# A vision tower on eight cores: broadcast rows, query sums, norm work and convolution taps are moved between engines

### What does this kernel compute?

```python
h = conv3x3_depthwise(x) + conv_b                 # x: (4, 64, 64, 64)
y = gelu(h @ proj_w.T + proj_b)                   # 256 features a token
h = y * rsqrt(mean(y * y) + 1e-4) * norm_w        # (4, 4096, 256)

x1 = layernorm(h)                                 # attention, 16 heads of 16
q, k, v = heads(x1 @ Wq + bq), heads(x1 @ Wk + bk), heads(x1 @ Wv + bv)
q, k = softmax(q, axis=-1), softmax(k, axis=-1)   # over the 16 of a head
d_inv = 1 / (q * k.sum(tokens)).sum(-1)
h = h + ((q @ (k.T @ v)) * d_inv + q) @ Wo + bo

x2 = layernorm(layernorm(h)) * ln1_g + ln1_b     # feed-forward part
u = layernorm(gelu(x2 @ ternary(w1).T + b1)) * ln2_g + ln2_b   # 1024 hidden
out = h + u @ ternary(w2).T + b2
```

### What does the change do?

The row of norm weights and the "last row" of weights, before loaded as copies for all 128 partitions (128 KB and 384 KB), are loaded as single rows by ScalarE's queue; TensorE multiplies them with a column of ones, and ScalarE copies the product to all partitions. The loads of `bo` and `b2` become one. The sums of the queries' softmax come out of the attention product as 8 more columns for each half of the heads; the query is transposed and multiplied before it is normalised, and GpSimd normalises it afterwards, only for the residual. Two of the four `norm_z` of each group go from ScalarE to VectorE. Four taps of blocks 2 to 4 are on TensorE in place of three. The order on all engines is written anew; among other things `compare`, `under` and `ternary` (the ternary weights) stand later on VectorE.

```diff
-PE_TAPS = (0, 9, 3, 3, 3)
+PE_TAPS = (0, 9, 4, 4, 4)
-NORM_Z = "AAAA"
+NORM_Z = "AADD"
-    CC = P + HH
+    CC = P + 2 * HH
...
+        last_row, norm_row = over1[0:1, 4 * D:7 * D], over1[0:1, 7 * D:8 * D]
-        rden = sb("rden", [P, T, KH, HH])
+        rden = sb("rden", [P, 2, T, KH, HH])
...
                 load_x(1)
-                load(norm_bc, broadcast(0), "norm_in")
                 load_x(2)
                 load(wqk_n, wqk_in, "wqk_in")
-                load(w_last, last_in.to_broadcast([P, 3 * D]), "wqk_in")
                 load_x(3)
...
-                load(bo_bc, broadcast(1), "bo_in")
-                load(b2_bc, broadcast(2), "b2_in")
+                load(bc[:, 1:3, :].rearrange("p k d -> p (k d)"), bc_in[:, D:3 * D].to_broadcast([P, 2 * D]), "bo_in")
...
+                def spread_rows(k, free, count):
+                    pe.wait_ge(S["row_done"], 1)
+                    pe.wait_ge(S["norm_in"], 32)
+                    need(pe, S[free], count)
+                    if k == 0:
+                        mm(psX[0][:, 0:D], one_row[:], norm_row, start=True, stop=True, skip_group_check=True)
+                        ins = mm(psX[0][:, D:2 * D], one_row[:], last_row[:, 2 * D:3 * D], start=False, stop=True, skip_group_check=True)
+                    else:
+                        ins = mm(psK[0][:], one_row[:], last_row[:, 0:2 * D], start=True, stop=True)
+                    ins.then_inc(S["spread_rows_done"], 1)
...
                 def transpose_q(m, h, free, count):
                     if h == 0:
-                        pe.wait_ge(S["q_done"], 2 * m + 2)
+                        pe.wait_ge(S["exp_done"], GA + m + 1)
...
                 def load_columns():
                     act.dma_start(cols[:], cols_in).then_inc(S["cols_in"], 16)
+                    act.dma_start(norm_row, bc_in[:, 0:D]).then_inc(S["norm_in"], 16)
+                    act.dma_start(last_row, last_in).then_inc(S["norm_in"], 16)
...
+                def take_rows(k):
+                    act.wait_ge(S["spread_rows_done"], k + 1)
+                    if k == 0:
+                        fn(norm_bc, psX[0][:, 0:D], ACT.Copy).then_inc(S["rows_spread"], 1)
+                        fn(w_last[:, 2 * D:3 * D], psX[0][:, D:2 * D], ACT.Copy).then_inc(S["rows_spread"], 1)
+                    else:
+                        fn(w_last[:, 0:2 * D], psK[0][:], ACT.Copy).then_inc(S["rows_spread"], 1)
...
+                def normalise_q(m, j):
+                    pool.wait_ge(S["rden_done"], T * m + 2 * j + 2)
+                    pool.wait_ge(S["qT_done"], 2 * m + 2)
+                    e = q_all[:, T * m + 2 * j:T * m + 2 * j + 2, :].rearrange("p t (n d) -> p t n d", d=HD)
+                    r = rden[:, 1, 2 * j:2 * j + 2, :, :].rearrange("p t h n -> p t (h n)").unsqueeze(3).to_broadcast([P, 2, NH, HD])
+                    tt(e, e, r, ALU.mult).then_inc(S["q_done"], 1)
...
                     for h in range(KH):
-                        ins = ts(kv[:, h, P:CC], mask[:].rearrange("p (n d) -> p n d", d=HD)[:, :, 0], m_sb[:, h, D - 1:D], None, ALU.mult)
+                        nc.vector.tensor_copy(kv[:, h, P + HH:CC], mask[:].rearrange("p (n d) -> p n d", d=HD)[:, :, 0])
+                        ins = ts(kv[:, h, P:P + HH], mask[:].rearrange("p (n d) -> p n d", d=HD)[:, :, 0], m_sb[:, h, D - 1:D], None, ALU.mult)
...
-                    nc.vector.reciprocal(rden[:, t, :, :], ps[:, :, P:CC]).then_inc(S["rden_done"], 1)
+                    need(dve, S["q_done"], 2 * (m - 1) + t // 2 + 1)
+                    nc.vector.reciprocal(rden[:, :, t, :, :], ps[:, :, P:CC].rearrange("p h (k n) -> p k h n", k=2)).then_inc(S["rden_done"], 1)
```

More of the change, by code:

```diff
@@ L588, in _ @@
[L588 to L596, removed]
+                transpose_q(2, 1, "yT_out", 2)
+                spread_folds("num_done", 8)
@@ L597, in _ @@
+                attend(2, 0, "num_done", 7)
+                transpose_y(1, 0, "qT_out", 5)
+                transpose_y(1, 1, "qT_out", 6)
+                attend(2, 1, "folded", 1)
+                logits(11, 1, "num_done", 10)
+                transpose_x2(0, 0, "yT_out", 3)
+                transpose_x2(0, 1, "yT_out", 4)
+                output_product(1, 0, "num_done", 9)
+                output_product(1, 1, "shift_done", 24)
                 up(0, 0)
-                output_product(1, 1, "shift_done", 24)
+                attend(2, 2, "h2_done", 3)
@@ L608, in _ @@
+                attend(3, 0, "num_done", 11)
+                transpose_y(2, 1, "qT_out", 8)
                 up(0, 4)
                 up(0, 5)
-                transpose_g(0, 2, "glo_done", 1)
+                attend(3, 1, "num_done", 12)
+                transpose_g(0, 0, "yT_out", 5)
+                transpose_g(0, 1, "yT_out", 6)
+                up(0, 6)
+                output_product(2, 0, "num_done", 13)
+                transpose_x2(1, 0, "glo_done", 1)
                 down(0, 0)
+                transpose_x2(1, 1, "glo_done", 2)
@@ L612, in _ @@
+                output_product(2, 1, "num_done", 14)
+                up(0, 7)
+                transpose_g(0, 2, "x2lo_done", 3)
                 down(0, 1)
-                up(0, 6)
-                transpose_y(2, 0, "glo_done", 3)
-                transpose_y(2, 1, "glo_done", 2)
+                up(1, 0)
+                transpose_g(0, 3, "x2lo_done", 4)
+                attend(3, 2, "h2_done", 5)
+                up(1, 1)
                 down(0, 2)
-                up(0, 7)
-                transpose_x2(1, 0, "yT_out", 5)
@@ L893, in _ @@
                 square_y(4, 1)
+                take_xT(1, 1)
+                norm_z(2, 0)
+                norm_z(2, 1)
+                gelu_y(5, 0)
+                square_y(5, 0)
+                take_xT(2, 0)
+                gelu_y(5, 1)
+                square_y(5, 1)
+                exps(0)
+                take_xT(2, 1)
+                exps(1)
                 norm_z(3, 0)
                 norm_z(3, 1)
-                norm_z(3, 2)
-                norm_z(3, 3)
-                take_xT(2, 0)
-                gelu_y(5, 0)
-                take_xT(2, 1)
-                gelu_y(5, 1)
-                exps(0)
-                square_y(5, 0)
-                square_y(5, 1)
-                exps(1)
+                gelu_y(6, 0)
                 take_xT(3, 0)
-                gelu_y(6, 0)
+                take_xT(3, 1)
                 gelu_y(6, 1)
@@ L947, in _ @@
                 exps(8)
-                exps(9)
                 take_qT(0, 0)
@@ L965, in _ @@
                 gelu_g(0, 1)
-                square_g(0, 0)
+                take_qT(3, 0)
+                take_qT(3, 1)
                 gelu_g(0, 2)
                 gelu_g(0, 3)
-                high_g(0, 0)
-                square_g(0, 1)
-                high_g(0, 1)
-                gelu_g(0, 4)
-                high_g(0, 2)
-                gelu_g(0, 5)
-                square_g(0, 2)
-                square_g(0, 3)
                 take_yT(2, 0)
                 take_yT(2, 1)
+                square_g(0, 0)
+                gelu_g(0, 4)
+                gelu_g(0, 5)
+                high_g(0, 0)
+                high_g(0, 1)
+                square_g(0, 1)
+                square_g(0, 2)
                 gelu_g(0, 6)
+                high_x2(1, 0)
+                square_g(0, 3)
+                high_x2(1, 1)
                 square_g(0, 4)
                 square_g(0, 5)
-                high_x2(1, 0)
-                high_x2(1, 1)
+                gelu_g(0, 7)
+                high_g(0, 2)
                 square_g(0, 6)
-                gelu_g(0, 7)
+                square_g(0, 7)
                 high_g(0, 3)
-                square_g(0, 7)
-                take_qT(3, 0)
                 gelu_g(1, 0)
-                take_qT(3, 1)
                 gelu_g(1, 1)
+                square_g(1, 0)
                 high_g(0, 4)
-                square_g(1, 0)
                 high_g(0, 5)
+                square_g(1, 1)
                 gelu_g(1, 2)
@@ L1003, in _ @@
                 high_g(1, 1)
+                square_g(1, 3)
+                square_g(1, 4)
+                take_yT(3, 0)
+                take_yT(3, 1)
                 gelu_g(1, 5)
-                take_yT(3, 0)
-                square_g(1, 3)
-                take_yT(3, 1)
                 gelu_g(1, 6)
+                high_x2(2, 0)
+                square_g(1, 5)
+                square_g(1, 6)
+                gelu_g(1, 7)
+                high_x2(2, 1)
+                square_g(1, 7)
                 high_g(1, 2)
-                square_g(1, 4)
@@ L1355, in _ @@
                 norm_h2(1, 3)
-                normalise(11, 0)
-                normalise(11, 1)
+                weigh_h(7)
+                normalise_q(3, 0)
+                add_q(3, 0)
                 add_sums(0)
-                add_q(3, 0)
+                power_h2(2)
                 means_g(0)
-                add_q(3, 1)
-                power_h2(2)
```

(195 more changed lines are left out.)

538 lines of the change are left out of this document (233 added, 305 removed).

### What does the profiler show before the change?

The page is one execution under the profiler, slowest core; times in us unless marked ns, Lnnn a source line. Parts: engine busy times, 40 slices in busy tenths (PEclk is TensorE's granted clock), DMA queues, the critical chain, the costliest instruction groups (busy, mean ns, idle before and its releaser), DMA issues. The chain is left out here.

```text
span 235.8 us, 4292 instructions; the slowest of 8 cores (233.0 to 235.8 us)
## 1 busy us (share of the span) xinstructions
PE 210.7 (89%) x1438; PEld 162.0 (69%) x1438; DVE 200.1 (85%) x408; ACT 150.5 (64%) x349; POOL 142.4 (60%) x197
## 2 busy tenths in 40 slices
PE   7994598696799999999999999999998999999990
PEld 5641256375677888888887776778876877777780
DVE  2737979997999999998878998996999897986675
ACT  4345467979898766111233138788876889889850
POOL 5359945586769986797996781783239146244030
PEclk9997759799999999999999999999999999999997
DMA  6899200000000000000000000000000200020014
GB/s 133 137 248 337 122 3 4 0 0 3 0 0 3 1 1 3 0 0 3 0 0 0 3 0 1 3 1 0 3 1 0 92 1 3 0 90 3 0 44 136
DMA packets 4536, 8.13 MB, mean 34 GB/s; under 512 B 545, under 2 KB 3106, under 8 KB 4258
## 3 DMA queue, kind: packets, MB, share of 16 engines
q1 hardware_dynamic: 4368, 7.84, 11.7%
q10 hardware_dynamic: 146, 0.02, 0.0%
HBM read 5.75 MB, written 2.10 MB: 33 GB/s over the span
## 5 line engine op out<-in xcount | busy, mean ns | idle before, releaser
L460 PE MATMUL psP<-w1T,xs 128*128 128x512 f16 x128 | 32.3, 379 | 0.5 <-DVE xs L1603 0.5
L349 PE MATMUL psM<-xs,e_keys 128*128 128x256 f32 x128 | 29.8, 382 | 1.2 <-POOL e_keys L1134 1.2
L1608 DVE SCALAR_TENSOR_TENSOR e_keys<-psX,g2c,xs 128x512 f16<-128x512 f32 x32 | 23.5, 742 | 8.6 <-ACT xs L832 8.6
L478 PE MATMUL psM<-w2T,xs 128*128 128x256 f16 x128 | 29.3, 273 | 0.0
L478 PE MATMUL psM<-w2T,e_keys 128*128 128x256 f16 x128 | 29.3, 272 | 0.0
L349 PEld LDWEIGHTS psM<-xs,e_keys 128*128 128x128 f32 x128 | 23.4, 190 | 5.1 <-POOL e_keys L1134 2.2
L340 PE MATMUL psK<-wqk_hi,xT_hi 128*128 128x256 f16 x96 | 26.2, 273 | 0.7 <-DVE xT_lo L1463 0.7
L832 ACT ACTIVATE xs<-psX,g2c 128x512 f16<-128x512 f32 x32 | 21.5, 685 | 7.9 <-PE psX L468 7.1
L340 PE MATMUL psK<-wqk_lo,xT_hi 128*128 128x256 f16 x96 | 26.2, 273 | 0.0
L340 PE MATMUL psK<-wqk_hi,xT_lo 128*128 128x256 f16 x96 | 26.2, 273 | 0.0
L819 ACT ACTIVATE late<-psP,gelu_scale 128x512 f32<-128x512 f32 x32 | 22.0, 687 | 3.9 <-PE psP L460 3.2
(11 more groups left out here) (167 smaller groups left out, 556.4 us busy)
## 6 DMA issues: line engine op xcount, KB each, us to landing
late<-in_w SPq DMA_DIRECT2D x2, 1024.0 KB, 11.8
out<-y SPq DMA_DIRECT2D x6, 256.0 KB, 2.2
xpad<-in_x SPq DMA_DIRECT2D x3, 264.0 KB, 9.8
late<-in_wqk SPq DMA_DIRECT2D x1, 512.0 KB, 10.8
b_bc<-in_b SPq DMA_DIRECT2D x1, 512.0 KB, 11.5
out<-y SPq DMA_DIRECT2D x4, 128.0 KB, 1.9
bc<-in_bc SPq DMA_DIRECT2D x3, 128.0 KB, 11.7
late<-in_last SPq DMA_DIRECT2D x1, 384.0 KB, 13.5
```

Of the source, the lines that this page charges most:

```text
L349: ins = mm(psM[0][:, h * D:(h + 1) * D], e_keys[:, a % ER, t, h * P:(h + 1) * P], xs[:, a % XR, t, :], start=(a == 0 and t == 0 and h == 0 ...
L460: ins = mm(psP[s % 2][:], xa[:, h, t * P:(t + 1) * P], w1T[:, h, n], start=False, stop=(k == len(parts) - 1), skip_group_check=True)
L478: ins = mm(psM[t // 2][:, (t % 2) * D:(t % 2 + 1) * D], ga[:, c % HB, t * P:(t + 1) * P], w2T[:, c, :], start=(c == 0 and t % 2 == 0 and g ...
L1608: stt(g_lo[:, c % HB, :], psX[c % 2][:], g2c[:, c:c + 1], g_hi[:, c % HB, :], ALU.mult, ALU.subtract).then_inc(S["glo_done"], 1)
```

### What were the times without the change?

| | |
|---|---|
| time, median of 3 runs | 237.47 us (236.85 to 237.81) |
| the profiled execution: its time / span of its slowest core | 237.49 us / 235.8 us |
| spans of the 8 cores | 233.0 to 235.8 us |
| granted TensorE clock, mean of a core | 0.964 to 0.974 |
| busy: PE / DVE / ACT / POOL | 210.7 / 200.1 / 150.5 / 142.4 us |

### What happened to the run time?

Change in run time: +1.5%.

The changed kernel takes 241.94 us (median of 5 runs, 239.70 to 245.39) against 237.47 us for the kernel before (236.67 to 237.81). Two of the five runs, the profiled one among them, belong to a slower state of the chip and are left out of the ratio, which is 1.0153, with a 95% interval of 1.0111 to 1.0195: slower by about 3.6 us.

A forecast was written before the change was run, and what follows sets the result against it. TensorE is full from 70 us, so only the front pays, held by x's last part and VectorE. Half of 3 plus 4 us, counted as 3.5 to 4, less 0.5 us for attention, gives 234.2 us, range 230.5 to 237.7.

The forecast's parts named there:

- The queries' sums count for nothing: Later stage: query sums and reciprocals leave VectorE, but the ternary work takes their place, so nothing was counted.
- The front gains 3.5 to 4 us, carried to the end: Front: half of the 7 us from earlier start and VectorE relief reaches the end, as TensorE is full from 70 us.
- An earlier x, 3 us: Front: 512 KB fewer loads ahead of the last part of x let TensorE start 3 us earlier.
- the 512 KB: Loads dropped ahead of the last part of x; at 99 to 191 GB/s worth 2.7 to 5 us, 3 counted.
- About 4 us of relief on VectorE: Front: VectorE loses three taps (3.0 us) and some 7 us of ternary work, gains 16 normalisations (5.6 us).
- A tap on TensorE, 0.81 us: TensorE gains three taps of 0.81 us and the spreading, 3 us in all, mostly in its idle time.
- The loads: Front: the loads lose 512 KB ahead of the last part of x, of which 3 us were counted.
- The strongest way to the other side, late ternary weights on a full VectorE, 239 us: Before the feed-forward part: ternary weights come late, TensorE waits 5 us more, giving 239 us; chance of slower 0.10.

### Why was the prediction wrong?

Forecast was 234.2 us and faster; measured were 241.94 us and a ratio of 1.0153. The main cause is that the queries' normalisation now stands on GpSimd between the attention product and the transposes of its result, y. With GpSimd's multiplications of the queries left out for 15 of 16 heads (and the projection's bias row loaded earlier), the kernel took 237.19 us in place of 239.88 us, ratios to the kernel before of 0.9946 and 1.0083. With the sums in the attention product as the only change to the old kernel, it took 242.86 us against 238.08 us, ratio 1.0191, and 239.63 us without the multiplications, ratio 1.0058. Both pairs put the multiplications at 1.3 to 1.4%, about 3.2 us.

Below, w2T stands for the ternary weights of the second feed-forward product, and M for the product of the keys; M's transposes and the last product of the feed-forward part are two marks in the work of TensorE.

- **The queries' sums count for nothing: the step that failed.** The step looked at VectorE's busy time, from which sums and reciprocals go. It did not ask when GpSimd can now multiply. Before, the queries were normalised ahead of the attention product; after, each half block needs the reciprocals of that product first, and then 1.06 us of multiplication and 1.27 us of addition in series. For block 0 the four instructions ran from 119.69 to 126.63 us, since one multiplication took 3.11 us, and TensorE waited 3.19 us. From M to the last product core 0 takes 115.3 us, before 111.9 us. On that way TensorE waited 3.2 us for GpSimd (before 0.7 us) and 2.0 us for VectorE (before 2.3 us): the wait that grew is the one for GpSimd.
- **A second loss, not seen: the clock in that stage.** TensorE's clock falls to half for a short stretch on some cores: with the bias row first, core 0 was granted 0.50 from 128 to 130 us. A core with the fall (0.91 from 120 to 140 us) is 1.4 us behind one without it (1.00). With the multiplications left out no core shows it. The chip's time is that of its slowest core, so this loss counts although some cores escape it. Why of two cores with the same wait of 3.2 us one falls and the other does not stays open.
- **The front gains 3.5 to 4 us, carried to the end: in part, and not by the terms that were counted.** On core 0 the transposes of M stand at 113.9 us, before at 116.9 us. But over all eight cores they stood at 114.9 to 117.9 us before and at 113.7 to 115.3 us with the bias row loaded earlier; the medians, 115.8 and 114.1 us, are 1.7 us apart. The next two points tell of the terms, 3 us from an earlier x and about 4 us of relief on VectorE. A term that nobody counted is the clock in the front: from 20 to 60 us the cores were granted 0.83 to 0.87 before and 0.91 to 0.96 with the bias row earlier. How the gain divides is not taken apart.
- **An earlier x, 3 us: not what held the front.** TensorE's 3.80 us of standing was read as a wait for the last part of x. On that core GpSimd stood 2.77 us for the load of the last row, VectorE 3.47 us for GpSimd, and TensorE's taps came right behind VectorE's first step at 20.32 us. With the loads gone VectorE's block began at 18.05 us there, 2.3 us earlier, and on core 0 0.9 us earlier; but the eight cores, at 17.5 to 20.3 us before, began at 18.1 to 18.6 us with the bias row earlier, so only the late ones gained. The rates used for the 512 KB, 99 and 191 GB/s, are means of windows with a DMA share of 0.26 and 0.83; from 10 to 20 us, at a share of 0.94, this core moved 259 GB/s, by which 512 KB are 2.0 us.
- **About 4 us of relief on VectorE: mis-sized.** A normalisation on VectorE was estimated at 0.35 us. The median is 0.40 us, but the first two took 1.33 and 1.35 us beside GpSimd, and the mean is 0.55 us: 16 of them cost 8.3 us and not 5.6 us. The ternary work that left the stage was 5.9 us and not 7. With three taps of 1.0 us that leaves a relief of about 1 us.
- **A tap on TensorE, 0.81 us: mis-sized.** That mean came from a stretch at a low clock. At a granted 1.00 eight taps took 3.70 us together, 0.46 us each.
- **The loads: blind to the small ones.** The bias row of 1 KB was put behind two new ones in ScalarE's queue. On core 7 the first bias product then waited until 8.30 us, the clock fell to 0.53 for 10 to 20 us, and the core took 240.0 us where core 0 took 235.1 us. With the bias row loaded first, all eight cores of the traced execution took 235.3 to 237.0 us and the ratio fell from 1.0153 to 1.0083; the intervals of the two overlap by a little, and other executions still had a core of up to 240.2 us.
- **The strongest way to the other side, late ternary weights on a full VectorE, 239 us: not by that wait.** Before the feed-forward part TensorE waited 0.50 us for VectorE, as before the change, and not 5 us more. What the late ternary weights did was to stretch one multiplication of GpSimd from 1.06 to 3.11 us at a place where TensorE waits for it. Before, w2T was made at 101.24 us, and three multiplications of GpSimd, of 1.04 us each elsewhere, took 5.13 us together around it, while TensorE was busy for 9.70 of the 10 us from 100 us on. VectorE has little slack left all the same: with the queries' softmax put back as before in the changed order, TensorE waited 2.46 us for VectorE, and 1.96 us for GpSimd, and the ratio was 1.0138.

The sum, on core 0: 3.0 us gained ahead of M, 3.4 us lost behind it, and on the slower cores the late bias row and the clock on top. Of the 3.4 us, 1.4 us are the multiplications where the clock does not fall: a core without the fall goes from 115.3 us between the marks to 113.9 us when they are left out. On a core with the fall the 1.4 us of the clock come on top, which is near the 3.2 us that the times of the whole chip show. The remaining 2.0 us against the old 111.9 us are not taken apart. About 1 us of it is TensorE's wait for GpSimd, which is still 1.7 us without the multiplications and was 0.7 us before, since making w2T then stretches the addition. Even without the multiplications and with the bias row first, the kernel stood at 0.9946 of the time before, where the forecast was 0.986.

The Trainium skill has the collision in "SBUF — State Buffer", section "Who interferes with whom": "A DVE instruction with two SBUF inputs contends with a GpSimd instruction that reads SBUF". The trace agrees: w2T is made from two SBUF inputs, and the GpSimd instruction beside it took 3.11 us in place of 1.06 us, and in another run 3.31 us in place of 1.27 us.

### What carries over to other kernels?

When work leaves a full engine, look at where its result is needed and what must now run in series before that, and on which engine; an engine that is not full over the whole kernel can still end the longest wait of a stage. When a small load is added to a queue, put it behind the ones that the first instructions need. And read all cores, not one: here the spread of the cores pointed to one cause and the fastest core to the other, and the gain of the front, read on a core that had been late before, looked larger than it was on most.

### What was not expected of the hardware?

- On core 7 TensorE stood from 6.1 to 8.3 us; a granted clock of 0.53 from 10 to 20 us followed, although TensorE was busy in all of these 10 us. In a run without the gap the same stretch was granted 1.00.
- In one run (the changed kernel with the queries' softmax put back as before, in the order that took 275.29 us) the clock stayed at 0.81 from 175 to 265 us on core 0, with TensorE busy for 90.00 of 90 us, and all eight cores had a mean of 0.851 to 0.867. That is neither 1.2 nor 2.4 GHz. The Trainium skill, "TensorE: Matmul & The Clock Gate", section "Seeing it yourself", names a current limit that brings a die to 13/16 of its clock, 0.81, when three or more of its cores run dense products. The figure agrees with this run. That in the profiled executions of all the other kernels the eight cores, with TensorE busy for 66 to 69 of 69 us, were granted 1.00 from 160 to 229 us does not, and why only this one fell was not found. In another execution of the same kernel cores 0 and 1 had a mean of 0.950 and 0.943 while the other two of their die had 0.851 and 0.855.
